# A filler ahead of the SBUF buffers: the first key buffer at byte 2,048, the second moved by 2,048 bytes

## The chip, the cores and the metric

The kernel runs on one core of a Trainium2 chip. The metric is the device time of one execution in microseconds (us), taken as the median of several runs. The core has a matrix engine (PE, whose loads of stationary operands the profile lists apart as PEld), a vector engine (DVE), a scalar engine (ACT), GpSimd (POOL) and SyncE (SP), which here only issues DMAs. SBUF, the on-chip memory, has 128 partitions; a buffer lies at the same bytes of each, so "the address" of a buffer below is its first byte within a partition.

## The reference: what is computed

Two layers on an input of 4 images x 256 channels x 64 x 64 pixels (N = 4,096 pixels). The first is self-attention over pixels with 16 features per pixel, the second a 3x3 convolution with binarized weights and inputs, batch normalization and a residual:

```
f = w1 x + b1                         # 16 x 4096 for each image
energy = f^T f                        # 4096 x 4096 for each image
x2 = x + 0.1 * x softmax(energy)^T
y = conv3x3(sign(x2), mean|w| * sign(w))
out = batchnorm(y) * gamma + beta + x2
```

## The kernel before

**Attention.** It takes some 1,720 of the 1,934 us of the profiled execution. The queries are cut into 32 tiles t of 512 (8 for each image b, so t = 8b + q), and each tile goes over the 4,096 keys in 16 groups g of 256 keys. One pair (t, g) is a step; there are 512, and in each the following is done:

- PE computes the energies of 256 keys x 512 queries by two matmuls (`energy`, line 430, into PSUM buffer `ee`). The stationary operand is a slice of 128 columns of the key buffer `T`; the moving one is the query buffer `U`, 512 columns. Both lie in partitions 0 to 63.
- PE computes energies of queries that come 22 steps later by two matmuls (`scan`, line 439, into `scw`). Here the stationary operand is a slice of `U`, the moving one 512 columns of `T`, both in partitions 64 to 127. DVE takes row maxima of them (line 658) and ACT the sums of exponentials (line 566); they give the softmax's shift and denominator ahead of time.
- ACT takes the exponential of the energies (`P`, line 555), POOL rounds it to `Ph` (line 847), and DVE forms the remainder `Pl` (line 668).
- PE multiplies with the values by 24 matmuls (`attend`, line 457). Twelve read partitions 0 to 63 and add up in `acct` (the "top"), twelve read partitions 64 to 127 and add up in `accb` (the "bottom"). The stationary operands are slices of `xh` and `xl`, the moving ones of `Ph` and `Pl`.

So each step has 28 matmuls in two streams of 14: the top stream (two energies and twelve to `acct`, partitions 0 to 63), and the bottom stream (two scans and twelve to `accb`, partitions 64 to 127). A matmul of either stream uses one half of the array's rows, and the two streams run beside each other. Every matmul of a step has 128 stationary and 512 moving columns of 4-byte values. In the code, image b reads the key buffer `T[b % 2]`:

```
T = [T0, sb("T1", [128, N], F32R)]
...
return pe.matmul(ee[:, k * QC:(k + 1) * QC], T[b % 2][0:S0, m * 128:(m + 1) * 128],
                 U[t % 2][0:S0, :], start=True, stop=True)
...
pe.matmul(sc[v % 2], U[t % 2][S0:128, i * 128:(i + 1) * 128],
          T[t // CH % 2][S0:128, j * 512:(j + 1) * 512], start=True, stop=True).then_inc(s_done, 1)
```

Images 0 and 2 have their keys in `T0`, images 1 and 3 in `T1`: energies of tiles t = 0 to 7 and 16 to 23 read `T0`, those of tiles 8 to 15 and 24 to 31 read `T1`. Since scans run 22 steps ahead, those of the last 22 steps of an image read the other buffer already. In groups 5 of tiles 2 and 4 of images 0 to 2 PE also computes the next image's features (`project`, line 421). At the head, before the first energies, scans of `T0` alone run (`scan_wide`, line 447).

**Convolution.** It follows from about 1,720 us on: 768 matmuls with 128 x 128 bf16 stationary operands from `wk` and moving operands from the buffers `An`, `Bn`, `Vn0`, `Vn1` and a part of `Yv` (line 1052; the first 24 at line 545), then batch normalization and the stores (DVE line 1110).

**Where buffers lie.** Buffers are laid out in the order in which the code asks for them. 1,024 bytes for DMA and four constants take the first 1,152 bytes. `T0` (16,384 bytes) comes first and its room is given back at once, so that `xn` (32,768 bytes), which follows, begins on the same byte; the kernel uses the second half of `xn` first, and the first half only when `T0` is done. Then come `An`, `Bn`, `fw`, `tab`, `wk`, the small buffer `al` (of which 8 bytes are used, `LINE` bytes reserved), and behind `al` the buffers of the attention (`T1`, `U`, `xh`, `xl`, `P`, `Ph`, `Pl` and smaller ones), which later give way to those of the convolution (`xr1`, `xr2`, `Yv`, `Vn0`, `Vn1` and others). The addresses, from the sizes in this order, and what is left of them over 512 and over 2,048:

| buffer | before: byte, over 512, over 2,048 | after: byte, over 512, over 2,048 |
|---|---|---|
| T0 and xn | 1,152, 128, 1,152 | 2,048, 0, 0 |
| An | 33,920, 128, 1,152 | 34,816, 0, 0 |
| Bn | 42,368, 384, 1,408 | 43,264, 256, 256 |
| wk | 60,352, 448, 960 | 61,248, 320, 1,856 |
| T1, xr1 | 72,704, 0, 1,024 | 74,752, 0, 1,024 |
| U0, U1 | 89,088 and 91,136, 0, 1,024 | 91,136 and 93,184, 0, 1,024 |
| xh, xl | 93,184 and 125,952, 0, 1,024 | 95,232 and 128,000, 0, 1,024 |
| P, Ph, Pl | 158,720, 166,912 and 179,200, 0, 1,024 | 160,768, 168,960 and 181,248, 0, 1,024 |
| Vn0 | 203,776, 0, 1,024 | 205,824, 0, 1,024 |
| Vn1 | 212,224, 256, 1,280 | 214,272, 256, 1,280 |

A slice of 128 columns of `T`, `xh`, `xl` or `U` is 512 bytes long, and one of 512 columns 2,048 bytes; the slices of a buffer begin at whole multiples of these behind its first byte.

Of the kernel before, what the change touches and what calls it, by code (L numbers as in the profile page):

```python
# [6 lines left out]
F32 = mybir.dt.float32  # L7
# [30 lines left out]
FJ = 128 // FQ  # L38
FU = N // (FJ * FW)
XP = 6  # L40
LINE = 64
XB = 3
XG = MT // 4
DEN = 10.0
# [1080 lines left out]
def build(nc, x, xt, w1r, cols, wn, wt, gb, rd, x2d, out):  # L1125
    with ExitStack() as ctx:
        def sb(name, shape, dt):
            return ctx.enter_context(nc.sbuf_tensor(name, shape, dt))

        def sem(name):  # L1130
            return ctx.enter_context(nc.semaphore(name))

        with nc.sbuf_tensor("T0", [128, N], F32R) as T0:
            pass
        xn = sb("xn", [128, CT, N], F32)
        An = sb("An", [128, VLEN], BF16)
        Bn = sb("Bn", [128, VLEN], BF16)
        fw = sb("fw", [128, PADLEN // 2], F32)
        tab = sb("tab", [128, PADLEN // 2], F32)
        wk = sb("wk", [128, CT, VK, 3, C], BF16)  # L1140
        al = sb("al", [128, LINE // 4], F32)[:, 0:CT]
        ee = ctx.enter_context(nc.psum_tensor("ee", [128, GW], F32))
        scw = ctx.enter_context(nc.psum_tensor("scw", [128, GW], F32))
        sems = (sem("w_in"), sem("w_signed"), sem("wk_done"), sem("al_done"),
                [sem(f"r_in0_{k}") for k in range(UN)], sem("pad_zero"), sem("signed"), sem("v_done"),
                sem("x2_stored"), sem("conv_filled"))
        shared = (xn, An, Bn, fw, tab, wk, al, ee, scw, sems)
        attention(nc, x, xt, w1r, cols, wn, wt, rd, x2d, T0, shared)
        convolution(nc, gb, x2d, out, shared)
# [33 lines left out]
```

## Time and profile before

| what | before |
|---|---|
| median of 3 runs | 1938.33 us (1935.78 to 1940.4) |
| profiled execution, its time | 1936.63 us |
| profiled execution, its span | 1934.5 us |
| PE busy | 1871.5 us, 97% of the span |
| DVE, ACT, POOL busy | 88%, 73%, 46% |
| mean granted clock of PE | 0.979 |

The span is from the first to the last instruction; some 2 us of the execution's time lie around it. A busy time counts the time in which at least one instruction of the engine runs, and matmuls overlap, so 97% says that PE hardly rests, and not that it works at its peak. What matters in this kernel is the time from the start of one matmul to the start of the next in the same stream.

### The profile page before, as it was taken

What the parts mean: (1) busy time and instruction counts of PE and PEld (TensorE: products, weight loads), DVE (VectorE), ACT (ScalarE), POOL (GpSimd) and SP (SyncE); (2) the same over time, 40 slices, a digit from 0 to 9 for tenths busy, and PEclk for the clock granted to TensorE, in tenths of its full rate; (3) what the DMA queues carried; (4) which work ended last, traced back from release to release, by engine and by line L of the source; (5) the groups of instructions that cost most, each with busy time, mean ns of one, the idle gap of its engine ahead of it and who ended that gap; (6) DMA issues with size and microseconds to landing.
All of it is one profiled execution on the core that took longest, in us unless ns stands there. A gap on an engine that the chain in (4) does not pass through costs nothing. (4 is left out here: it accounts for less than half of the span.)

```text
span 1934.5 us, 39547 instructions
## 1 busy us (share of the span) xinstructions
PE 1871.5 (97%) x15232; PEld 1612.9 (83%) x15232; DVE 1707.4 (88%) x2375; ACT 1415.8 (73%) x2787; POOL 896.5 (46%) x616
## 2 busy tenths in 40 slices
PE   6899999999999999999999999999999999999991
PEld 2798988889998999999988888889899999874440
DVE  7788988989998889999998889899999998867788
ACT  5777777778877777788777777788777777653335
POOL 5444444444444444444444444444444445259941
PEclk7899999999999999999999999999999999999996
DMA  7111211111211211122112110122110112335019
GB/s 226 32 44 57 66 32 44 33 65 49 75 50 60 62 41 41 32 74 92 60 49 71 32 39 21 37 80 65 33 32 31 32 33 79 110 124 214 1 45 389
DMA packets 57516, 133.33 MB, mean 69 GB/s; under 512 B 9840, under 2 KB 9840, under 8 KB 56432
## 3 DMA queue, kind: packets, MB, share of 16 engines
q1 hardware_dynamic: 57232, 130.71, 20.0%
q8 instruction: 120, 1.97, 0.4%
q14 instruction: 68, 0.56, 0.1%
q10 hardware_dynamic: 96, 0.10, 0.0%
HBM read 84.45 MB, written 33.62 MB: 61 GB/s over the span
## 5 line engine op out<-in xcount | busy, mean ns | idle before, releaser
L847 POOL CAST Ph<-P 128x1024 fp32r<-128x1024 f32 x496 | 712.0, 1436 | 902.2 <-ACT P L555 902.2
L566 ACT ACTIVATE scw<-scw,nb 128x512 f32<-128x512 f32 (+1 forms) x988 | 655.8, 664 | 286.5 <-DVE nb L658 286.3
L658 DVE TENSOR_REDUCE nb<-scw 128x1 f32<-128x512 f32 (+1 forms) x988 | 680.2, 689 | 143.2 <-PE scw L439 139.6
L457 PE MATMUL accb<-Ph,xh 64*128 64x512 f32 x2048 | 801.6, 391 | 0.0
L457 PE MATMUL acct<-Ph,xh 64*128 64x512 f32 x2048 | 798.1, 390 | 1.3 <-ACT tb L576 1.3
L457 PE MATMUL accb<-Ph,xl 64*128 64x512 f32 x2048 | 794.6, 388 | 0.0
L457 PE MATMUL acct<-Ph,xl 64*128 64x512 f32 x2048 | 794.3, 388 | 0.0
L668 DVE TENSOR_TENSOR Pl<-P,Ph 128x1024 fp32r<-128x1024 f32 x512 | 627.5, 1226 | 17.2 <-ACT Ph L560 13.1
L457 PE MATMUL acct<-Pl,xh 64*128 64x512 f32 x2048 | 632.8, 389 | 0.0
L457 PE MATMUL accb<-Pl,xh 64*128 64x512 f32 x2048 | 630.9, 388 | 0.0
L555 ACT ACTIVATE P<-ee 128x1024 f32<-128x1024 f32 x512 | 526.1, 1028 | 80.3 <-PE ee L430 72.9
L457 PEld LDWEIGHTS acct<-Ph,xh 64*128 64x128 f32 x2048 | 377.7, 184 | 36.7 <-issue 7.6
L457 PEld LDWEIGHTS acct<-Ph,xl 64*128 64x128 f32 x2048 | 378.0, 185 | 27.7
L457 PEld LDWEIGHTS acct<-Pl,xh 64*128 64x128 f32 x2048 | 377.2, 184 | 27.1
L439 PE MATMUL scw<-T,U 64*128 64x512 f32 x980 | 387.2, 395 | 0.3 <-ACT scw L566 0.3
L457 PEld LDWEIGHTS accb<-Ph,xl 64*128 64x128 f32 x2048 | 377.0, 184 | 8.6
L457 PEld LDWEIGHTS accb<-Ph,xh 64*128 64x128 f32 x2048 | 377.1, 184 | 8.2 <-issue 0.3
L457 PEld LDWEIGHTS accb<-Pl,xh 64*128 64x128 f32 x2048 | 377.1, 184 | 7.7
L430 PE MATMUL ee<-U,T 64*128 64x512 f32 x1024 | 324.4, 396 | 3.2 <-DMA U<-rows_t 2.0
L430 PEld LDWEIGHTS ee<-U,T 64*128 64x128 f32 x1024 | 190.1, 186 | 17.6 <-ACT accb L566 2.6
L566 ACT ACTIVATION_READ_ACCUMULATOR scw<-scw,nb 128x1 f32 x988 | 196.9, 199 | 0.0
L439 PEld LDWEIGHTS scw<-T,U 64*128 64x128 f32 x980 | 180.7, 185 | 9.5 <-ACT scw L566 4.5
(175 smaller groups left out, 1276.9 us busy)
## 6 DMA issues: line engine op xcount, KB each, us to landing
wk<-xt SPq DMA_DIRECT2D x32, 512.0 KB, 4.1
xres<-x SPq DMA_DIRECT2D x32, 512.0 KB, 3.7
x<-xres SPq DMA_DIRECT2D x32, 512.0 KB, 2.7
xr<-x SPq DMA_DIRECT2D x24, 512.0 KB, 8.7
out<-xr SPq DMA_DIRECT2D x24, 512.0 KB, 5.0
R<-rd SPq DMA_DIRECT2D x32, 256.0 KB, 3.2
xn<-x SPq DMA_DIRECT2D x16, 512.0 KB, 13.2
An<-x SPq DMA_DIRECT2D x12, 512.0 KB, 5.5
```

The costliest lines, as they stand in the source:

```text
L430: return pe.matmul(ee[:, k * QC:(k + 1) * QC], T[b % 2][0:S0, m * 128:(m + 1) * 128], U[t % 2][0:S0, :], start=True, stop=True)
L439: pe.matmul(sc[v % 2], U[t % 2][S0:128, i * 128:(i + 1) * 128], T[t // CH % 2][S0:128, j * 512:(j + 1) * 512], start=True, stop=True).then ...
L457: return pe.matmul(to[:, :], w[rows, g * GM + k, c * 128:(c + 1) * 128], p[rows, s, k * QC:(k + 1) * QC], start=g == 0 and i == 0, stop=g ...
L555: mm = nc.scalar.activation(P[:, e % 2, :], ee[:], ACT.Exp)
L566: nc.scalar.activation(to, to, ACT.Exp, bias=nb[:, t % 2, w:w + 1], accum_out=bsum[:, t % 2, w:w + 1]).then_inc(bsum_done, 1)
L658: nc.vector.tensor_reduce(nb[:, t % 2, w:w + 1], of, AX.X, ALU.max, negate=True).then_inc(nmax_done, 1)
L668: nc.vector.tensor_tensor(Pl[:, e % RP, :], P[:, e % 2, :], Ph[:, e % RP, :].bitcast(F32), ALU.subtract).then_inc(pl_done, 1)
L847: nc.gpsimd.tensor_copy(Ph[:, e % RP, :], P[:, e % 2, :]).then_inc(ph_done, 1)
```

## The change

Two constants and one line. `skip`, a buffer that nothing reads or writes, is asked for ahead of `T0`, so that `T0`, `xn`, `An`, `Bn`, `fw`, `tab`, `wk` and `al` begin 896 bytes later. `al` reserves 1,216 bytes in place of 64, so that everything behind it begins 896 + 1,152 = 2,048 bytes later.

```diff
@@ -38,7 +38,8 @@
 FJ = 128 // FQ
 FU = N // (FJ * FW)
 XP = 6
-LINE = 64
+SKIP = 896
+LINE = 1216
 XB = 3
 XG = MT // 4
 DEN = 10.0
@@ -1130,6 +1131,7 @@
         def sem(name):
             return ctx.enter_context(nc.semaphore(name))
 
+        sb("skip", [128, SKIP // 4], F32)
         with nc.sbuf_tensor("T0", [128, N], F32R) as T0:
             pass
         xn = sb("xn", [128, CT, N], F32)
```

No engine's list of instructions changes: the same instructions stand in the same order with the same waits, and only the addresses in them differ (and the numbers of the lines behind the inserted ones, by one or two).

## Rows read from the trace of the kernel before

**Rows 1.** The page: engines' busy time, and the granted clock in 40 slices.

```profile
PE 1871.5 (97%) x15232; PEld 1612.9 (83%) x15232; DVE 1707.4 (88%) x2375; ACT 1415.8 (73%) x2787; POOL 896.5 (46%) x616
...
PEclk7899999999999999999999999999999999999996
```

**Rows 2.** Groups by line, PE, 108.6 to 370: count, busy us, mean ns, idle before.

```profile
L430 PE MATMUL ee<-U,T 64*128 64x512 f32 x160 | 51.1, 399 | 0.0
```

**Rows 3.** Line 430, tile 5, then tile 11: count, ns min/median/max, first and last start.

```profile
L430 PE MATMUL ee<-U,T x32: 398/400/401, 320.8 to 369.9; 64*128 64x512 f32 x32
...
L430 PE MATMUL ee<-U,T x32: 386/386/392, 633.7 to 681.6; 64*128 64x512 f32 x32
```

**Rows 4.** Timeline of PE in tile 3: start us, us, engine, line, operation.

```profile
231.01 0.40 PE L430 MATMUL ee<-U,T 64*128 64x512 f32 x1
...
231.25 0.40 PE L430 MATMUL ee<-U,T 64*128 64x512 f32 x1
...
231.49 0.39 PE L457 MATMUL acct<-Ph,xh 64*128 64x512 f32 x1
...
234.26 0.40 PE L430 MATMUL ee<-U,T 64*128 64x512 f32 x1
```

**Rows 5.** Timeline of PE in tile 11.

```profile
633.71 0.39 PE L430 MATMUL ee<-U,T 64*128 64x512 f32 x1
...
633.94 0.39 PE L430 MATMUL ee<-U,T 64*128 64x512 f32 x1
...
634.17 0.39 PE L457 MATMUL acct<-Ph,xh 64*128 64x512 f32 x1
...
636.89 0.39 PE L430 MATMUL ee<-U,T 64*128 64x512 f32 x1
```

**Rows 6.** Lines 430 and 439 in tile 7, 427 to 474.

```profile
L430 PE MATMUL ee<-U,T x30: 398/400/401, 428.2 to 474.0; 64*128 64x512 f32 x30
...
L439 PE MATMUL scw<-T,U x29: 386/386/493, 427.7 to 473.5; 64*128 64x512 f32 x29
```

**Rows 7.** Lines 430 and 439 near the end of image 1, 861 to 885.

```profile
L430 PE MATMUL ee<-U,T x16: 385/386/493, 861.9 to 884.4; 64*128 64x512 f32 x16
...
L439 PE MATMUL scw<-T,U x15: 392/392/458, 862.1 to 884.4; 64*128 64x512 f32 x15
```

**Rows 8.** Line 430 over tiles 1 to 7, 9 to 15 and 17 to 23.

```profile
L430 PE MATMUL ee<-U,T x224: 387/398/401, 108.6 to 474.0; 64*128 64x512 f32 x112
...
L430 PE MATMUL ee<-U,T x224: 383/386/493, 529.5 to 887.7; 64*128 64x512 f32 x112
...
L430 PE MATMUL ee<-U,T x224: 387/398/401, 944.0 to 1309.3; 64*128 64x512 f32 x112
```

**Rows 9.** Line 430 in tiles 0, 8 and 16, the first of images 0, 1 and 2.

```profile
L430 PE MATMUL ee<-U,T x32: 387/401/792, 54.8 to 105.6; 64*128 64x512 f32 x32
...
L430 PE MATMUL ee<-U,T x32: 386/386/497, 477.0 to 526.5; 64*128 64x512 f32 x32
...
L430 PE MATMUL ee<-U,T x32: 388/398/497, 890.7 to 941.0; 64*128 64x512 f32 x32
```

**Rows 10.** Line 447, the scans at the head.

```profile
L447 PE MATMUL scw<-T,U x16: 387/625/792, 17.8 to 52.2; 48*128 48x512 f32 x16
```

**Rows 11.** Line 1052, the convolution, by buffer of the moving operand.

```profile
L1052 PE MATMUL pm<-Vn,wk x144: 379/379/386, 1754.0 to 1884.6; 128*128 128x512 bf16 x144
...
L1052 PE MATMUL pm<-An,wk x96: 376/379/386, 1732.6 to 1895.1; 128*128 128x512 bf16 x96
```

**Rows 12.** Line 1110, the last additions on DVE, by buffer.

```profile
L1110 DVE SCALAR_TENSOR_TENSOR xr<-Yv,sm,xr x19: 1266/1279/1878, 1877.4 to 1927.1; 128x1024 f32<-128x1024 int16 x19
L1110 DVE SCALAR_TENSOR_TENSOR xn<-Yv,sm,xn x6: 1267/1280/3102, 1893.7 to 1922.3; 128x1024 f32<-128x1024 int16 x6
```

**Rows 13.** DMA issues by line, 1700 to 1935: count, KB each, median us to landing.

```profile
out<-xr SPq DMA_DIRECT2D x24, 512.0 KB, 5.0
out<-xn SPq DMA_DIRECT2D x8, 512.0 KB, 6.3
```

## The prediction

> **What bounds the kernel now.** I read the page first, then the groups by line on PE, then lines 430 and 439 tile by tile, and at the end the timeline of PE in two tiles. The page has PE busy for 97% of the span, DVE 88%, ACT 73%, and the granted clock at full, so 2.4 GHz, in all slices but the first two and the last [rows 1]. That PE is the bound is to be seen in the groups: in a stretch of image 0 the 160 energy matmuls have no idle time of PE ahead of them [rows 2]. So a step takes as long as the longer of its two streams of 14 matmuls, and what a matmul costs is the time to the next one's start in its stream.
>
> The lines by tile show two speeds. In tile 5, an image in T0, an energy matmul takes 400 ns in the median and the first of the tile's energies starts 49.1 us before the last; in tile 11, an image in T1, 386 ns and 47.9 us [rows 3]. Between these starts lie 15 steps, so a step is 1.2 / 15 = 0.08 us longer with T0. The timeline shows where. In the top stream with T0 the starts lie 0.24, 0.24 us apart (231.01, 231.25, 231.49), and the next step's first energy follows after 3.25 us [rows 4]; with T1 they lie 0.23 and 0.23 apart, and the next step follows after 3.18 us [rows 5]. Only some 0.02 of the 0.08 us falls on the two energies themselves; the rest comes out in the twelve matmuls behind them, none of which reads T.
>
> Which of T's two uses is it? Scans run 22 steps ahead of energies, so near an image's end the two read different buffers. In tile 7 energies read T0 and scans T1: the energy takes 400 ns, the scan 386 [rows 6]. Near the end of image 1 energies read T1 and scans T0: 386 and 392 [rows 7]. So each use of T0 is dear by itself: as stationary operand some 14 ns on the matmul (and 0.08 us a step in all), as moving operand 6 ns on the matmul. The latter lies in the bottom stream, which is the shorter one today: two scans at 6 ns against 80 ns in the top stream.
>
> What sets T0 apart from T1, U, xh, xl, Ph and Pl, the other operands of these matmuls? Of all of them it alone begins at a byte that leaves 128 over a multiple of 512; all others leave 0. It is also the only one that lies in the first 64 KB. The trace has one T0 only and can't tell these two apart; the change moves the first and keeps the second.
>
> **The change part by part.** No instruction is added, removed or moved, and no wait. All of it is addresses.
>
> T0 to byte 2,048, energies. Its slices then begin at multiples of 512, as T1's do. I take it that images 0 and 2 then run as image 1 does, which has the same features to compute and the same loads for the next image. Tiles 1 to 7 take 474.0 - 108.6 = 365.4 us from first to last energy, tiles 17 to 23 take 365.3, and tiles 9 to 15, the pattern, take 358.2 [rows 8]. That is 7.2 + 7.1 us. The first tiles: tile 16 takes 944.0 - 890.7 = 53.3 us up to the next, tile 8 takes 529.5 - 477.0 = 52.5 [rows 8, 9], so 0.8. Tile 0 has the filling of the pipeline in it (a longest energy of 792 ns, [rows 9]); I count 12 of its 16 steps at 0.08, so 1.0. The last steps of tiles 7 and 23 lie outside these differences: 2 x 0.08, so about 0.1. Sum: 16.2 us.
>
> As a control, 0.08 us on 7 + 7 + 1 tiles of 16 steps and those 12 is 252 x 0.08 = 20.2 us. The 4 us between are what is late next: in image 1 the longest energy takes 493 ns, where none in T0's tiles takes over 401 [rows 8], so a faster PE meets waits there that a slower one doesn't. The sum goes by the tiles of image 1 as they are and so has these waits in it.
>
> T0 to byte 2,048, scans. All moving operands of these matmuls begin 1,024 above a multiple of 2,048 today, T0's alone 1,152 above; after the change T0's begin at 0. This remainder no row shows. From below: 0, as with T1 (386 ns, [rows 6]). From above: a scan costs its stream as much as an energy of T0 does now, 80 ns for the two of a step. The nearest row is T0's own scan with 6 ns more [rows 7]. I take 0, because whatever unit of bytes makes 1,152 dear and 1,024 cheap, 2,048 is a multiple of it. Were the 6 ns to stay, the bottom stream would become the longer one by 12 ns in the 104 + 128 steps whose scans read T0: 232 x 0.012 = 2.8 us back.
>
> T1, U, xh, xl, P, Ph, Pl and all behind them move together by 2,048 bytes. Their remainders over 2,048 stay, and their distances from each other too. U0 and U1 lie 2,048 bytes apart and serve even and odd tiles; both stand in the row of tiles 9 to 15, where every energy but a few has 386 ns [rows 8]. I take 0.
>
> Head: the scans ahead of the first energy are spread from 387 to 792 ns [rows 10], and others set their pace; 44 of them at 6 ns would be 0.3 us at most. I take 0.
>
> Convolution: An goes from 128 over a multiple of 512 to 0, and Vn0 and Vn1, which leave 0 and 256 and share a row, stay. An's matmuls and theirs have the same median of 379 ns, within 376 and 386 [rows 11]. So 0; with all 768 at either end it is -2.3 to +5.4 us. On DVE the additions into xn (128 over) and xr take 1,280 and 1,279 ns [rows 12]: 0. Stores from xn land after 6.3 us and those from xr after 5.0 [rows 13]; the difference has their place in the queue in it, and since the stores end the kernel, at most 1.3 us could come or go, once.
>
> Sum: the span of 1934.5 falls by 16.2 to 1918.3; with the 2.1 us around it the profiled execution would take 1920.4. The median of the runs stands 1.7 us above the profiled time, so 1922.1.
>
> Two rules of the Trainium skill speak against the change. "SBUF — State Buffer", section "Door 1: The DMA port swizzle", states lines of 16 bytes and a penalty for each access that crosses into a new one; 1,152 is a multiple of 16, so by it T0's reads cost the same before and after, and the sum would be 0. The same page, "Who interferes with whom", gives PE read ports of its own and has it wait for nobody, by which T0's place would not matter either. The 400 against 386 ns of [rows 3] don't agree with the two, unless something other than the place makes T0 dear.
>
> **The rivals.**
>
> No change: T0 is dear for a reason that the change keeps, say because it lies in the first 64 KB, far from U, which the same matmul reads. For it: every slow row has T0 in it, and only one address of T0 was ever seen. Against it: An, in the same 64 KB, is read as fast as Vn above 200 KB [rows 11], though in bf16 and as moving operand; and the cost is the same to a nanosecond or two across tiles with quite different traffic (398 to 401 in tile 5 and in tile 7, [rows 3, 6]). Time: 1938.
>
> Slower: the scans' new remainder of 0 puts them at odds with U's slices or with the other stream's reads, and the bottom stream becomes the longer one. It decides against the change from 80 ns a step on, that is 40 ns a scan, where the 232 steps give back what the energies gain. At twice that, 80 ns a scan, another 232 x 0.08 = 18.6 us are lost: 1957. For it: the energies' cost shows that 14 ns on one matmul can bring 80 to its stream. Against it: that was with a remainder that no other operand has; slices of xh, T1 and U begin at every multiple of 512 and none of them is dear.
>
> Part of it: the energies get cheap, the scans keep 6 ns: 1925. This lies within the forecast.
>
> **How the numbers follow.** Forecast, with the part: 0.82. No change: 0.10. Slower: 0.08. The forecast's own spread is some 3 us down (the convolution's 2.3, the head's 0.3, the stores) and 8 up (the scans' 2.8, the convolution's 5.4), and the median itself moves by some 2 us either way (1935.78 to 1940.4 in three runs). So the range is 1916 to 1932; it leaves out the two rivals. Within 0.2%, or 3.9 us, a measurement of this kernel can't be told from no change. All that the forecast holds lies beyond that, so faster 0.82, same 0.10, slower 0.08.
>
> **What would show it.** Line 430 in tiles 0 to 7 and 16 to 23 at a median of 386 ns, tiles 1 to 7 and 17 to 23 within about 358 us each, and line 439 at 386 where scans read T0, would show each step right. Line 430 still at 398 to 400 there means that the place was not the cause, and line 439 well above 392, with idle gaps in the top stream only, that the scans took the bound. Line 1052 away from 379 would put the difference into the convolution. If line 430 is at 386 and the tiles are still above 362 us, what is late next was larger than image 1 shows.

## The result and the profile after

The changed kernel takes 1921.3 us in the median, beside 1939.4 us for the kernel before on the same chip: a ratio of 0.991, with a 95% interval of 0.989 to 0.993. The forecast was 1922.1. One of the changed kernel's four executions, the profiled one, was disturbed and took 5,522 us, so everything below is read from a second job of the same code, `e1_again`: 1922.6 us in the median (1921.1 to 1924.7), beside 1936.5 us before, a ratio of 0.993 (0.991 to 0.995). Its profiled execution has a span of 1919.0 us, 15.6 us less than before.

> The changed kernel unaltered, for its trace (the one at hand is of an execution in which every matmul ran at a fraction of its speed). Theory (T0's remainder of 128 over 512 bytes made it dear): 1921 us; line 431, the energies, at a median of 386 ns in tiles 0 to 7 and 16 to 23 as in T1's, a step there 3.17 us instead of 3.25; tiles 1 to 7 and 17 to 23 within some 358 us each; scans of T0 at 386 ns. Rival (the gain comes from the convolution or the stores, the remainder has no part): energies still at 398 to 400 ns and steps of 3.25 us in T0's tiles, the 18 us missing behind 1720 us.

PE is still the engine that hardly rests. From the page:

```profile
PE 1854.7 (97%) x15232; PEld 1636.2 (85%) x15232; DVE 1700.4 (89%) x2375; ACT 1414.3 (74%) x2787; POOL 914.7 (48%) x616
```

Its busy time has fallen by 16.8 us [rows 1], with the same 15,232 matmuls. The lines by tile show which of them. Line 431 is the energies' line now (430 before), line 440 that of the scans (439); tile 5 is in an image with its keys in T0:

```profile
L431 PE MATMUL ee<-U,T x32: 385/386/393, 315.5 to 363.3; 64*128 64x512 f32 x32
```

In the median 386 ns in place of 400, and 47.8 us from first to last start in place of 49.1: what tile 11 had before with T1, to 0.1 us [rows 3]. The timeline of PE in tile 3 shows the same in one step:

```profile
224.22 0.39 PE L431 MATMUL ee<-U,T 64*128 64x512 f32 x1
...
224.45 0.39 PE L431 MATMUL ee<-U,T 64*128 64x512 f32 x1
...
224.67 0.39 PE L458 MATMUL acct<-Ph,xh 64*128 64x512 f32 x1
...
227.39 0.39 PE L431 MATMUL ee<-U,T 64*128 64x512 f32 x1
```

The starts lie 0.23 and 0.22 us apart and the next step begins after 3.17 us, where T0's step took 3.25 [rows 4]. The scans that read T0 are found near the end of image 1, now from 852 to 876 us:

```profile
L440 PE MATMUL scw<-T,U x15: 386/386/394, 852.2 to 874.5; 64*128 64x512 f32 x15
```

They take 386 ns; before it was 392 [rows 7]. So the 6 ns went too, and the new remainder of 0 over 2,048 brought nothing in their place.

Where the 15.6 us came from is read from the energies over the stretches of tiles, answering [rows 8] and [rows 9]:

```profile
L431 PE MATMUL ee<-U,T x32: 386/386/794, 55.2 to 104.3; 64*128 64x512 f32 x32
...
L431 PE MATMUL ee<-U,T x224: 385/386/453, 107.3 to 465.3; 64*128 64x512 f32 x112
...
L431 PE MATMUL ee<-U,T x32: 384/386/503, 468.2 to 518.4; 64*128 64x512 f32 x32
...
L431 PE MATMUL ee<-U,T x224: 385/386/467, 521.4 to 879.4; 64*128 64x512 f32 x112
...
L431 PE MATMUL ee<-U,T x32: 385/386/500, 882.3 to 932.5; 64*128 64x512 f32 x32
...
L431 PE MATMUL ee<-U,T x224: 383/386/459, 935.4 to 1293.4; 64*128 64x512 f32 x112
...
L431 PE MATMUL ee<-U,T x34: 385/386/493, 1296.4 to 1349.7; 64*128 64x512 f32 x34
```

The last row has the first two energies of tile 25 in it; the same stretch before ran from 1312.4 to 1365.1. A tile's time is taken from its first energy to the first of the next tile:

| stretch | change forecast, us | change measured, us |
|---|---|---|
| up to the first energy | 0 | +0.4 |
| tile 0 | -1.0 | -1.7 |
| tiles 1 to 7 | -7.2, and -0.1 for the last step | -7.5 |
| tile 8 | 0 | +0.6 |
| tiles 9 to 15 | 0 | -0.3 |
| tile 16 | -0.8 | -0.2 |
| tiles 17 to 23 | -7.1, and -0.1 for the last step | -7.4 |
| tile 24 | 0 | +0.6 |
| tiles 25 to 31 | 0 | +0.1 |
| convolution and end | 0 | -0.2 |
| sum | -16.2 | -15.6 |

(The parts are differences of rounded rows; each can be 0.1 us off.) From the last energy on, the kernel takes 215.9 us, and 216.1 before. The rows there, of the convolution's matmuls, the last additions on DVE and the stores:

```profile
L1053 PE MATMUL pm<-Vn,wk x144: 378/380/387, 1738.7 to 1869.3; 128*128 128x512 bf16 x144
...
L1053 PE MATMUL pm<-An,wk x96: 377/380/387, 1717.3 to 1879.8; 128*128 128x512 bf16 x96
```

```profile
L1111 DVE SCALAR_TENSOR_TENSOR xr<-Yv,sm,xr x19: 1268/1280/1853, 1862.1 to 1911.7; 128x1024 f32<-128x1024 int16 x19
L1111 DVE SCALAR_TENSOR_TENSOR xn<-Yv,sm,xn x6: 1267/1280/3108, 1878.4 to 1907.0; 128x1024 f32<-128x1024 int16 x6
```

```profile
out<-xr SPq DMA_DIRECT2D x24, 512.0 KB, 4.4
out<-xn SPq DMA_DIRECT2D x8, 512.0 KB, 5.6
```

An's matmuls and Vn's went from 379 to 380 ns together [rows 11], though An alone changed its remainder over 512, and the additions stand where they stood [rows 12]. The stores land 0.6 and 0.7 us sooner [rows 13], xn's no more than xr's.

### The profile page after: what moved, and what is told of

It reads as the page before. It is cut to its first block and busy times, and to the rows that moved or that the text cites. A ratio compares the mean times of both kernels' runs of the same rounds, so it can differ in the third digit from the quotient of the medians.

```text
span 5520.3 us, 39547 instructions
## 1 busy us (share of the span) xinstructions
PE 5471.6 (99%) x15232; PEld 2980.2 (54%) x15232; DVE 1700.7 (31%) x2375; ACT 1437.9 (26%) x2787; POOL 717.6 (13%) x616
## 5 line engine op out<-in xcount | busy, mean ns | idle before, releaser
L458 PE MATMUL accb<-Ph,xl 64*128 64x512 f32 x2048 | 1909.7, 932 | 0.0
L458 PE MATMUL acct<-Ph,xh 64*128 64x512 f32 x2048 | 1908.1, 932 | 0.0
L458 PE MATMUL acct<-Ph,xl 64*128 64x512 f32 x2048 | 1907.3, 931 | 0.0
L458 PE MATMUL accb<-Ph,xh 64*128 64x512 f32 x2048 | 1900.2, 928 | 0.0
L458 PE MATMUL acct<-Pl,xh 64*128 64x512 f32 x2048 | 1657.3, 932 | 0.0
L458 PE MATMUL accb<-Pl,xh 64*128 64x512 f32 x2048 | 1656.5, 932 | 0.0
L458 PEld LDWEIGHTS acct<-Ph,xh 64*128 64x128 f32 x2048 | 777.3, 380 | 400.8 <-issue 400.2
L458 PEld LDWEIGHTS acct<-Ph,xl 64*128 64x128 f32 x2048 | 778.0, 380 | 392.2 <-issue 392.2
L440 PE MATMUL scw<-T,U 64*128 64x512 f32 x980 | 917.8, 937 | 0.2 <-ACT scw L567 0.2
L431 PE MATMUL ee<-U,T 64*128 64x512 f32 x1024 | 829.2, 933 | 2.1 <-DMA U<-rows_t 1.3
L669 DVE TENSOR_TENSOR Pl<-P,Ph 128x1024 fp32r<-128x1024 f32 x512 | 622.8, 1216 | 125.1 <-ACT Ph L561 91.0
```

What stands on the lines that cost most here:

```text
L458: return pe.matmul(to[:, :], w[rows, g * GM + k, c * 128:(c + 1) * 128], p[rows, s, k * QC:(k + 1) * QC], start=g == 0 and i == 0, stop=g ...
L669: nc.vector.tensor_tensor(Pl[:, e % RP, :], P[:, e % 2, :], Ph[:, e % RP, :].bitcast(F32), ALU.subtract).then_inc(pl_done, 1)
```

## The experiments

The theory: T0 is dear in itself, by where its first byte lies in a unit of bytes (I took 512), and every stationary slice cut across that unit costs, whichever buffer it belongs to. The rivals: the gain comes from what moves along (T1, U and the rest); any move of T0 would do; T0 is dear because it lies in the first 64 KB. "Remainder" below is what an address leaves over a multiple. Apart from `e1_again` and `e8_all_2048`, with four executions each, every variant was executed once, so it is judged by the times of its matmuls and steps in the trace first, and by its time as a whole second.

### One part of the change alone, and other places for T0

The first three change only what is reserved ahead of T0 and in `al`; T1 and all behind it stay where the change puts them.

`e2_t0_1152` undoes the filler: T0 is at 1,152 again, T1 and the rest are moved.

```diff
-SKIP = 896
-LINE = 1216
+LINE = 2112
...
-        sb("skip", [128, SKIP // 4], F32)
```

> No filler, T0 back at byte 1,152, T1 and all behind it where the change puts them (74,752). Theory: T0 alone carries the gain, so the time is back at 1936 to 1939 us, energies of T0 at 400 ns, a step of 3.25 us. Rival (moving T1, U, xh, xl, P, Ph, Pl by 2,048 bytes carries it): about 1921 us, energies of T0 at 386 ns.

`e3_t0_1664` puts T0 at 1,664, again 128 over a multiple of 512, in another place:

```diff
-SKIP = 896
-LINE = 1216
+SKIP = 512
+LINE = 1600
```

> T0 at byte 1,664: another address, but again 128 over a multiple of 512; T1 and all behind it as in the change. Theory (the remainder over 512 decides): as before the change, 1936 to 1939 us, energies of T0 at 400 ns, a step of 3.25 us. Rival (byte 1,152 was bad by itself, or any move of T0 away from it helps): about 1921 us.

`e4_t0_1536` puts it at 1,536, a multiple of 512 but not of 1,024:

```diff
-SKIP = 896
-LINE = 1216
+SKIP = 384
+LINE = 1728
```

> T0 at byte 1,536, a multiple of 512 and not of 1,024 or 2,048; T1 and all behind it as in the change. Theory (a multiple of 512 is enough for the stationary slices, which are 512 bytes long): about 1921 us, energies of T0 at 386 ns, a step of 3.17 us. Rival (T0 must begin at a multiple of 1,024 or 2,048, say because its moving slices are 2,048 bytes long): between 1921 and 1939 us, with energies or scans of T0 above 386 ns.

Measured: 1936.6, 1941.2 and 1920.0 us, beside 1936.5 before and 1922.6 for the change. Line 430 or 431 in tile 5 of the three, in this order:

```profile
L430 PE MATMUL ee<-U,T x32: 398/400/402, 320.9 to 369.9; 64*128 64x512 f32 x32
```

```profile
L431 PE MATMUL ee<-U,T x32: 398/400/401, 325.4 to 374.4; 64*128 64x512 f32 x32
```

```profile
L431 PE MATMUL ee<-U,T x32: 383/386/388, 314.0 to 361.9; 64*128 64x512 f32 x32
```

The filler alone carries the whole gain; T1, U and the rest, moved by 2,048 bytes, do nothing. (The filler shifts xn, An, Bn and wk as well, but the matmuls whose steps changed read none of these; of what it shifts they read T0 alone.) It isn't any move: 1,664 is as dear as 1,152, to the nanosecond. And it isn't 2,048 or 1,024 that counts: 1,536 is as cheap as 2,048. The span of `e3_t0_1664` is 4.6 us longer than that of `e2_t0_1152`, and 4.1 of it lie ahead of the first energy, which came at 59.6 us instead of 55.5. I take this as no cost of the address, since the place of the first energy differs between executions in the same way at a cheap address too (`e7_t0_1280`, below); it wasn't tried by repeats.

A step of 3.25 us, from `e2_t0_1152`, shows how the cost spreads. The top stream's matmuls of one step (start, us):

```profile
350.13 0.40 PE L430 MATMUL ee<-U,T 64*128 64x512 f32 x1
...
350.37 0.40 PE L430 MATMUL ee<-U,T 64*128 64x512 f32 x1
...
350.61 0.39 PE L457 MATMUL acct<-Ph,xh 64*128 64x512 f32 x1
...
350.85 0.39 PE L457 MATMUL acct<-Ph,xl 64*128 64x512 f32 x1
...
352.93 0.39 PE L457 MATMUL acct<-Pl,xh 64*128 64x512 f32 x1
...
353.15 0.39 PE L457 MATMUL acct<-Pl,xh 64*128 64x512 f32 x1
...
353.38 0.40 PE L430 MATMUL ee<-U,T 64*128 64x512 f32 x1
```

The two energies are followed after 0.24 us each, and so is the first matmul to `acct`; behind it the distances vary between 0.22 and 0.24. With T0 at 2,048 it is 0.227 all along (3.173 / 14). Twelve matmuls that don't read T0 thus carry most of the 0.08 us, as in [rows 4].

### T1 in place of T0

`e5_t1_off` keeps T0 at 2,048 and puts T1 128 over a multiple of 512 (74,880), with everything behind it on a multiple of 512 again:

```diff
-LINE = 1216
+LINE = 1344
...
+        sb("gap", [128, 480], F32)
```

> T0 at 2,048 as in the change, but T1 now 128 bytes over a multiple of 512 (74,880); a gap behind it keeps U, xh, xl, P, Ph and Pl at 1,024 over a multiple of 2,048. Theory (the remainder of 128 over 512 makes a key buffer dear wherever it lies): the cost moves to images 1 and 3: energies of T1 at 400 ns and steps of 3.25 us in tiles 8 to 15 and 24 to 31, T0's at 386 and 3.17; some 16 us come back, 1936 to 1939 us. Rival (T0 was dear for lying in the first 64 KB or next to other buffers): T1's energies stay at 386 ns, 1921 us.

Measured: 1937.2 us, beside 1938.2 before. The energies in tile 5 (T0) and tile 11 (T1):

```profile
L432 PE MATMUL ee<-U,T x32: 383/386/388, 316.5 to 364.4; 64*128 64x512 f32 x32
...
L432 PE MATMUL ee<-U,T x32: 398/400/401, 628.9 to 678.0; 64*128 64x512 f32 x32
```

The two buffers have changed roles: images 1 and 3 now have the step of 3.25 us and T0's images that of 3.17. So the rival of the first 64 KB falls: T1 at 74,880 pays as T0 did, and T0 in the first 64 KB pays nothing.

### U off, and everything on multiples of 2,048

`e6_u_off` shifts U by 128 and leaves all else:

```diff
+        sb("gap0", [128, 32], F32)
         U lines
+        sb("gap1", [128, 480], F32)
```

> T0 and T1 as in the change, but U0 and U1 begin 128 bytes over a multiple of 512; gaps keep all others at their remainder. U is the stationary operand of scans and the moving one of energies, the other way round than T. Theory (a stationary operand off by 128 costs its stream 80 ns a step for two loads, a moving one 6 ns each): scans at some 400 ns, energies at 392, steps of 3.25 us in nearly all tiles, set by the bottom stream, some 490 x 0.08 = 39 us less what waits hide: 1950 to 1961 us. Rival (only T, or only the top stream, has this cost): 1921 to 1928 us.

Measured: 1935.8 us, some 13 us above `e1_again`. This lies between the two expectations and fits neither: a stationary slice of U pays, but less than one of T0 does. Energies (U moving) and scans (U stationary) in tile 5:

```profile
L433 PE MATMUL ee<-U,T x32: 383/388/392, 317.9 to 366.5; 64*128 64x512 f32 x32
...
L442 PE MATMUL scw<-T,U x31: 390/393/402, 318.3 to 366.5; 64*128 64x512 f32 x31
```

and a step's first scan, with the first scan of the next step:

```profile
350.49 0.39 PE L442 MATMUL scw<-T,U 64*128 64x512 f32 x1
...
353.69 0.39 PE L442 MATMUL scw<-T,U 64*128 64x512 f32 x1
```

3.20 us in place of 3.173: two scans with a shifted stationary slice cost their stream some 26 ns a step, 13 each. On the expectation's 490 steps that is an estimated 13 us, about what was measured. The two energies of T0 cost 80. The two cases differ in one thing to be seen in the program: the energies stand back to back, and the scans have six matmuls to `accb` between them. That became the next theory; `e9_apart_1152` tests it.

`e8_all_2048` puts T1, U, xh, xl, P and Ph on multiples of 2,048, to see whether anything is left to gain:

```diff
-LINE = 1216
+LINE = 192
```

> T0 at 2,048 as in the change, and T1, U, xh, xl, P, Ph, Pl moved as well so that all begin at multiples of 2,048 (T1 at 73,728). Theory (512 is the unit, nothing is left to gain): the same as the change, 1919 to 1924 us, all matmuls of a step 227 ns apart. Rival (moving slices of 2,048 bytes that begin at a multiple of 2,048 are cheaper than those that begin 1,024 above one): below 1917 us, matmuls less than 227 ns apart.

Measured: 1921.5 us (1921.0 to 1922.0), a ratio of 0.991 (0.989 to 0.993) to before, the same as the change's. The step in tile 5 takes 3.17 us in both, and scans take 386 ns; multiples of 2,048 bring nothing beyond the change.

### Which unit

`e7_t0_1280` puts T0 at 1,280, 256 over a multiple of 512:

```diff
-SKIP = 896
-LINE = 1216
+SKIP = 128
+LINE = 1984
```

> T0 at byte 1,280, which leaves 256 over a multiple of 512; T1 and all behind it as in the change. Theory (what counts is that a stationary slice of 512 bytes begins at a multiple of 512): T0's energies above 386 ns and steps above 3.17 us, 1930 to 1945 us. Rival (a multiple of 256 is enough): energies at 386 ns, 1921 us.

`e11_t0_1216` puts it at 1,216, 192 over a multiple of 256:

```diff
-SKIP = 896
-LINE = 1216
+SKIP = 64
+LINE = 2048
```

> T0 at byte 1,216, which leaves 192 over a multiple of 256 and 64 over one of 128; T1 and all behind it as in the change. Theory (a stationary slice has to begin at a multiple of 256 and any other remainder costs the same): energies of T0 at 400 ns, steps of 3.25 us, 1936 to 1939 us. Rival (the cost grows or falls with the remainder): energies of T0 neither at 386 nor at 398 to 401 ns, another step.

Measured: 1924.7 us (before: 1938.2) and 1931.2 (before: 1938.7). Tile 5 of each:

```profile
L431 PE MATMUL ee<-U,T x32: 383/386/388, 319.8 to 367.6; 64*128 64x512 f32 x32
```

```profile
L431 PE MATMUL ee<-U,T x32: 388/390/392, 319.4 to 367.8; 64*128 64x512 f32 x32
```

At 1,280 the energies are as cheap as at 2,048, so the unit is 256 bytes and not 512: slices of 512 bytes that begin at 256 over are as good as any. Its span is 3.6 us longer than that of `e1_again`, and its first energy comes 4.2 us later (59.4 us, beside 55.2), so the attention behind it is as quick. At the head the features' matmuls on Bn took 592 ns in the median with the change and 1,057 here; rows of the change, then of this kernel:

```profile
L422 PE MATMUL acct<-Bn,xn x8: 589/592/617, 10.9 to 12.2; 128*32 128x512 f32 x8
```

```profile
L422 PE MATMUL acct<-Bn,xn x8: 924/1057/1061, 11.6 to 14.2; 128*32 128x512 f32 x8
```

What makes the head late is open: `e3_t0_1664`, as late, has 1,059 ns there, but `e8_all_2048`, whose first energy comes at 55.2 us, has 908.

At 1,216 the cost is of another form: an energy takes 390 ns and not 400, and the scans pay more than at 128. A scan and the second next, one step later (start, us):

```profile
350.34 0.39 PE L440 MATMUL scw<-T,U 64*128 64x512 f32 x1
...
353.57 0.39 PE L440 MATMUL scw<-T,U 64*128 64x512 f32 x1
```

That is 3.23 us, some 54 ns above 3.173, so 27 ns a scan, where 128 over costs a scan 6 ns [rows 7]. It is the bottom stream that sets the step here; the top one alone would take 3.20. Two places of this run show each stream by itself (medians): in tile 7 the energies still read T0 and start 3.20 us apart, while the scans, which read T1 already, start 3.17 apart; in tile 15 the energies read T1 with 3.17, and the scans read T0 with 3.23. My expectation that every remainder but 0 costs the same was wrong. Why 192 is mild on the stationary slice and hard on the moving one is open.

### The two energies apart

The two loads of T0's slices no longer stand back to back: the second energy is issued after the third matmul to `acct`. `e9_apart_1152` has T0 at 1,152, `e10_apart_2048`, the control, at 2,048.

```diff
-                if 0 <= e < NG:
+                if 0 <= e < NG and n < 0:
                     energy(e, 1).then_inc(e_done, 1)
...
+                            if i == 2 and c == 0 and e < NG:
+                                energy(e, 1).then_inc(e_done, 1)
```

> T0 back at byte 1,152 (T1 and all behind it as in the change), and the second energy of a step issued after the third of the twelve matmuls to acct in place of right behind the first; the same matmuls otherwise. Theory (a stationary load off by 128 costs a lone matmul some 13 ns, as the scans with a shifted U showed, and the 80 ns of a step come of two such loads back to back): steps of T0's tiles at 3.20 us, some 252 x 0.05 = 13 us below the kernel with T0 at 1,152 and the old order, 1924 to 1928 us. Rival (80 ns for two loads wherever they stand): steps of 3.25 us, 1936 to 1939 us.

> The control: the same new order of the second energy, with T0 at 2,048 as in the change. Both theories: steps of 3.17 us in all tiles, 1919 to 1924 us; if the later energy makes ACT or POOL late, steps grow in all tiles and the kernel with T0 at 1,152 has to be held against this one.

Measured: 1941.9 and 1937.1 us. Energies in the timeline of PE, of `e9_apart_1152` and then of the control:

```profile
349.75 0.39 PE L430 MATMUL ee<-U,T 64*128 64x512 f32 x1
...
350.68 0.39 PE L430 MATMUL ee<-U,T 64*128 64x512 f32 x1
...
352.95 0.39 PE L430 MATMUL ee<-U,T 64*128 64x512 f32 x1
```

```profile
348.59 0.39 PE L431 MATMUL ee<-U,T 64*128 64x512 f32 x1
...
351.76 0.39 PE L431 MATMUL ee<-U,T 64*128 64x512 f32 x1
```

The step takes 3.20 us with T0 at 1,152 and 3.17 at 2,048: 0.027 us for two loads apart, in place of 0.080 back to back. With the 26 ns of the two scans in `e6_u_off` that is the same price of 13 ns a load. In the trace each shifted energy is followed 8 ns later than in the control, and the matmul ahead of each 5 ns later. So what the energies paid before is mostly the price of two shifted loads in a row, 80 ns and not 2 x 13.

The new order is no way to a better kernel. Its second energies come later, and the exponential waits for them; the last tile of the attention in the control shows it on ACT, and beside it the steps on PE:

```profile
1689.64 1.03 ACT L558 ACTIVATE P<-ee 128x1024 f32<-128x1024 f32 x1 [1.51 <-PE ee L431]
```

```profile
1691.63 0.50 PE L431 MATMUL ee<-U,T 64*128 64x512 f32 x1
...
1695.08 0.50 PE L431 MATMUL ee<-U,T 64*128 64x512 f32 x1
```

Those steps take 3.45 us. So both kernels missed their expected times (1924 to 1928 us, and 1919 to 1924), and their times can't be held against those of the old order; what is held against each other are their step times in tile 5.

## Why the prediction was right, and where it missed

**The energies.** Right in mechanism and size. 386 ns, 3.17 us a step, 358.0 us for tiles 1 to 7 and for tiles 17 to 23, where the sum had 358.2. That T0's place alone is the cause was argued before; `e2_t0_1152` (the rest moved, no gain), `e3_t0_1664` (T0 moved, no gain), `e4_t0_1536` (another place, the whole gain) and `e5_t1_off` (T1 made dear) have shown it.

**The unit.** The prediction had T0 apart from the others by its remainder over 512. All it could see was 128 against 0, and 512 was too large: at 256 over a multiple of 512 the energies cost nothing extra (`e7_t0_1280`). This changes nothing in the time, since 2,048 is a multiple of either.

**The scans.** I took 0 for their new remainder, with 2.8 us back if their 6 ns stayed. They are at 386 ns: 0 it was, and of the rival "part of it" nothing is left. One small term was put at nothing: the prediction called the bottom stream the shorter one, but in the last 22 steps of image 1, where scans read T0 and energies T1, it was the longer one (steps of 3.19 us beside 3.17). Tile 15 took 51.2 us before and takes 51.0 now, which is most of the 0.3 us of tiles 9 to 15.

**The first tiles of an image: the term that was mis-sized.** I priced tile 16 by tile 8 (52.5 us, so -0.8) and left tiles 8 and 24 at 0. Measured: tile 16 53.1 us, so -0.2, and tiles 8 and 24 +0.6 each. The pattern was wrong: tile 8 had 52.5 us only because T0's tiles, with their longer steps, stood before it. The first four steps of an image's first tile take 13.6 us behind tiles with steps of 3.25 us, and 14.2 behind tiles with steps of 3.17. Before the change that was 13.6 in tiles 8 and 24 and 14.2 in tile 16; with the change it is 14.2 in all three; and in `e5_t1_off`, where T1's tiles have the steps of 3.25 us, it is 14.2, 13.6 and 14.2 in tiles 8, 16 and 24. In the first tile of an image DVE has the next image's values to split as well, and in the first 13 us of tile 8 of the changed kernel it is busy throughout:

```profile
core 0: us, PE busy (x) PEld busy (x) DVE busy (x) ACT busy (x) POOL busy (x), PEclk, DMA share, GB/s
468.30:481.30 13.00, 12.54 (x106) 10.15 (x104) 13.00 (x17) 11.47 (x26) 4.75 (x4) 1.00 0.39 123
```

One of its rounds there, in the timeline of DVE:

```profile
467.05 1.21 DVE L669 TENSOR_TENSOR Pl<-P,Ph 128x1024 fp32r<-128x1024 f32 x1
468.18 0.68 DVE L659 TENSOR_REDUCE nb<-scw 128x1 f32<-128x512 f32 x1
468.78 0.92 DVE L677 TENSOR_TENSOR xl<-wk,xh 128x512 fp32r<-128x512 f32 x1
469.62 0.68 DVE L659 TENSOR_REDUCE nb<-scw 128x1 f32<-128x512 f32 x1
470.22 1.21 DVE L669 TENSOR_TENSOR Pl<-P,Ph 128x1024 fp32r<-128x1024 f32 x1
```

Its four operations follow without a gap and take 3.17 us, just PE's step; two rounds later, from 473.40 us on, two results of the tile before (line 688) stand in it, and it takes 3.52 us. I read this as DVE setting the pace for these steps, in either kernel; a PE that comes out of faster tiles meets it earlier and waits. The wait that the rows name in the first step goes by way of ACT: PE's scan at 468.65 us waits until ACT (line 567) has emptied its buffer. The first four steps of tile 8 took 3.17, 3.17, 4.03 and 3.21 us before, 13.6 us in all, and take 3.49, 3.21, 4.27 and 3.24 now, 14.2: that is the 0.6. Tile 16 gains 0.08 us on each of ten steps and gives most of it back in two, where a scan waits for ACT to empty its buffer and the second energy starts with it (timeline of PE in tile 16):

```profile
922.16 0.50 PE L431 MATMUL ee<-U,T 64*128 64x512 f32 x1
...
922.83 0.50 PE L440 MATMUL scw<-T,U 64*128 64x512 f32 x1 [0.17 <-ACT scw L567]
922.83 0.50 PE L431 MATMUL ee<-U,T 64*128 64x512 f32 x1
```

0.67 us between two energies that otherwise lie 0.23 apart. The two steps take 3.43 and 3.75 us; but in tile 8, the pattern, they took 3.44 and 3.72 before, so this was in the forecast. What it lacked in tile 16 too is the 0.6 of the first four steps. The three tiles together missed by 0.6 + 0.6 + 0.6 = 1.8 us. That the bound passes from PE to DVE in these steps is read from the timelines; no run took work off DVE there, so it isn't shown by experiment. That the speed of the tiles before decides is shown by `e5_t1_off`.

**Tile 0 and the rest.** Tile 0 gained 1.7 us where I counted 1.0 (12 steps). The twelve steps brought their 1.0; the rest lies in one step, the third, with 6.32 us before and 5.47 now. In `e8_all_2048`, with T0 at 2,048 as well, this step takes 6.39 us, so that part was luck. These 0.7 us, 0.9 more from tiles 1 to 7, 9 to 15, 17 to 23 and the end, and 0.4 lost at the head hid two thirds of the miss of 1.8 us, so that the sum stands 0.6 from its forecast of 16.2. T1, U and the rest at 0: right, by `e2_t0_1152`. The convolution, DVE's additions and the stores at 0: right within 0.2 us.

**The two rules of the Trainium skill.** "SBUF — State Buffer", "Door 1: The DMA port swizzle", has lines of 16 bytes and a penalty for each access that crosses into a new one, and its section "Who interferes with whom" has PE wait for nobody; by either the sum was 0. The runs go against that use of them: 1,152, 1,216, 1,280, 1,536, 1,664 and 2,048 are all multiples of 16, and T0's step takes 3.25 us at 1,152 and 1,664, 3.23 at 1,216 and 3.17 at the other three; here the measurement decides.

**The rivals.** "No change", by the first 64 KB, fell with `e5_t1_off`. "Slower", by scans at odds with U's slices at a remainder of 0, fell with 386 ns; with T0, T1, U and xh all at 0 over 2,048 (`e8_all_2048`) it is 386 as well. Its remark that 14 ns on one matmul can bring 80 to its stream was true of two loads back to back only.

## What to carry to other kernels

Begin buffers that PE reads for matmuls of 4-byte values at multiples of 256 bytes, for stationary and moving operands alike; one small buffer of odd size ahead of them shifts all that follow. To find such a case compare the same instruction over buffers that take turns: a constant difference of some ns that follows the buffer, whatever the traffic, points to its address. And price a faster stage by the tile that follows an equally fast one: where a second engine is full for a few steps, a faster PE only comes earlier to its wait.

## What the runs showed of the hardware

- The cost of an address has a unit of 256 bytes: none at multiples of it (1,280, 1,536, 2,048), and at 128 over 3.25 us a step in place of 3.17, on T0 and on T1.
- Two loads of stationary slices at 128 over cost their stream 80 ns back to back, most of it in matmuls that read other buffers, and 27 ns apart, most of it on the two themselves. What in PE makes it so isn't shown; the recorded weight loads hardly differ (186 ns for T0's slices in tile 5 before, 184 with the change).
- The size of the remainder counts: T0 at 128 over costs its two energies together 80 ns (400 ns each) and a scan 6; at 192 over it costs the two energies only 27 ns (390 ns each) and a scan 27.
- The convolution's bf16 matmuls don't show it, neither for the moving operand nor for the stationary one: An, at 128 over and then at 0, took the same time as Vn both times (379 and 380 ns), and with `wk` at 192 over a multiple of 256 before, 64 with the change and 0 in `e11_t0_1216` the matmuls took 379, 380 and 379 ns.
